# Attention features without folded weights, and block-masked keys placed by DMA, in a decoder layer on 8 cores

**Trace summary.** One profiled execution on the slowest core, in us unless ns is written; L12 is line 12 of the kernel. 1 busy time (PEld: TensorE's weight loads), 2 busy tenths in 40 slices (PEclk: granted clock), 3 DMA queues, 4 the chain that ended last, 5 costly groups with the idle time before them and its releaser, 6 DMA issues.

```text
span 132.1 us, 3541 instructions; the slowest of 8 cores (130.2 to 132.1 us)
## 1 busy us (share of the span) xinstructions
PE 114.5 (87%) x1327; PEld 97.5 (74%) x1327; DVE 90.9 (69%) x241; ACT 86.9 (66%) x182; POOL 59.7 (45%) x96
## 2 busy tenths in 40 slices
PE   7792999999994977879998899999957999999961
PEld 2230898987882954857796798999957999999930
DVE  0328366566659679899979794879886678778721
ACT  3008269999999782596588558756893566766640
POOL 8408702987048320469002001558613465566650
PEclk9996579999999999999999959999996899999997
DMA  3799950000000007200000000000000000100001
GB/s 66 174 255 309 314 193 7 0 5 0 10 0 0 5 5 242 98 0 5 0 5 0 0 0 5 2 0 0 2 5 0 0 0 5 40 0 2 5 0 40
DMA packets 2417, 5.94 MB, mean 45 GB/s; under 512 B 224, under 2 KB 1632, under 8 KB 2016
## 3 DMA queue, kind: packets, MB, share of 16 engines
q1 hardware_dynamic: 2400, 5.71, 14.8%
HBM read 5.45 MB, written 0.26 MB: 43 GB/s over the span
## 4 chain that ended last, share of the span: by engine, by line
PE 55%; DVE 21%; ACT 9%; DMA 5%; issue 4%; POOL 3%; SPq 2%; POOLq 1%; DVEq 0%; ACTq 0%
PE bank L1062 12%; PE bank L1063 11%; PE bank L1064 11%; DMA att<-att_in 5%; DVE negm L838 4%; PE bank L1068 4%; PE bank L1112 4%; DVE xn L773 3%; PE bank L1304 3%; PE bank L1238 3%; ACT KB L530 1%; DVE MM L851 1%; DVE QS L831 1%; PE bank L1131 1%; ACT HMK L524 1%
## 5 line engine op out<-in xcount | busy, mean ns | idle before, releaser
L574 ACT ACTIVATE phi<-bank,rt 128x256 f32<-128x256 f32 x34 | 16.2, 475 | 12.0 <-PE bank L1064 12.0
L439 POOL TENSOR_TENSOR KS<-expf,HMK 128x256 fp32r<-128x256 f32 x18 | 13.2, 736 | 19.6 <-ACT HMK L585 19.6
L439 POOL TENSOR_TENSOR KS<-expf,HC 128x256 fp32r<-128x256 f32 x16 | 11.9, 742 | 9.7 <-ACT HC L585 9.6
L902 DVE SCALAR_TENSOR_TENSOR upm<-bank,rt,phi 128x256 f32<-128x256 f32 x22 | 10.6, 482 | 4.6 <-ACT phi L574 4.4
L554 ACT ACTIVATE PT<-bank 128x512 f32<-128x512 f32 x16 | 8.8, 599 | 3.6 <-PE bank L1238 3.6
L413 POOL TENSOR_TENSOR GATE<-raw_gate,GATE 128x384 fp32r<-128x384 f32 (+1 forms) x6 | 5.7, 973 | 11.4 <-ACT GATE L596 11.4
L912 DVE TENSOR_TENSOR expf<-upm,bank 128x256 f32<-128x256 f32 x22 | 9.3, 422 | 2.3
L1062 PE MATMUL bank<-XTH,GATE 128*128 128x256 f32 x34 | 10.9, 319 | 0.0
L838 DVE TENSOR_REDUCE negm<-bank 128x4 f32<-128x512 f32 x16 | 10.3, 683 | 0.8 <-PE bank L1218 0.6
L530 ACT ACTIVATE KB<-KS,xat 128x512 fp32r<-128x512 f32 x16 | 10.7, 717 | 0.0
L1063 PE MATMUL bank<-XTL,GATE 128*128 128x256 f32 x34 | 9.9, 291 | 0.0
(11 more groups left out here) (179 smaller groups left out, 373.6 us busy)
## 6 DMA issues: line engine op xcount, KB each, us to landing
raw_gate<-gate_in SPq DMA_DIRECT2D x1, 1088.0 KB, 12.4
raw_up<-up_in SPq DMA_DIRECT2D x1, 1088.0 KB, 14.6
raw_gate<-down_in SPq DMA_DIRECT2D x1, 1088.0 KB, 5.0
xat<-xat_in SPq DMA_DIRECT2D x1, 775.5 KB, 8.2
fold<-fold_in SPq DMA_DIRECT2D x2, 192.0 KB, 4.7
X<-x_in SPq DMA_DIRECT2D x2, 128.0 KB, 3.9
ctxT<-ctx_in SPq DMA_DIRECT2D x1, 256.0 KB, 8.6
out<-XB SPq DMA_DIRECT2D x2, 128.0 KB, 1.8
```

The costliest lines, as they stand in the source:

```text
L439: pool.tensor_tensor(HL[n % 4], hid[n % 4], HH[n % 4].bitcast(F32), ALU.subtract).then_inc(f_hl, 1)
L574: act.activation(silu[n % 3], gu_bank[n % 2][:, 0:LW], ACT.Silu, bias=of(rt, RT, "gate_b")[:, u:u + 1]).then_inc(f_s, 1)
L902: dve.scalar_tensor_tensor(out=dst, in0=gu_bank[n % 2][:, LW:2 * LW], scalar=of(rt, RT, "up_b")[:, u:u + 1], in1=silu[n % 3], op0=ALU.add, ...
```

**Timings so far.**

| what | value |
|---|---|
| time, median of 3 runs | 136.89 us (134.28, 136.89, 137.14) |
| the profiled execution | 134.02 us, span of its slowest core 132.1 us |
| spans of the 8 cores | 130.2 to 132.1 us |
| busy, share of the span | PE 87%, VectorE (DVE) 69%, ScalarE (ACT) 66%, GpSimd (POOL) 45% |
| normalised input of lane 0 ready (end of DVE xn) | 5.98 us |
| data of lane 1 landed (start of its DVE stats) | 8.01 us |
| first feature product starts | 13.70 us |
| last feature exponential ends | 45.68 us |
| granted TensorE clock, 6 to 13.7 us, 13.7 to 20 us, 20 to 49 us | 0.83, 0.67, 1.00 of full |

**Computes.**

```python
def layer(x, ctx_512, ...):                         # x: 32 x 128 x 128, ctx_512: 32 x 128 x 64
    x = x + attn(layernorm(x))
    x = x + xattn(layernorm(x), ctx_512, ctx_512)
    x = x + ffn(layernorm(x))
    return x

def attn(x):                                        # 8 heads of 16, blocks of 32 tokens
    q, k, v = split(x @ w_qkv.T, 3)
    qp = elu(einsum('bhcsd,hdf->bhcsf', q, proj)) + 1.0      # proj: 8 x 16 x 128
    kp = elu(einsum('bhcsd,hdf->bhcsf', k, proj)) + 1.0
    kv = einsum('bhcsf,bhcsd->bhcfd', kp, v)
    z = 1.0 / (einsum('bhcsf,bhcf->bhcs', qp, kp.sum(axis=3)) + 1e-08)
    return (einsum('bhcsf,bhcfd->bhcsd', qp, kv) * z[..., None]) @ w_out.T + b_out

def xattn(q, k, v):                                 # 16 heads of 8
    qh, kh, vh = q @ Wq + bq, k @ Wk + bk, v @ Wv + bv        # then split into heads
    return softmax(qh @ kh.T / sqrt(8)) @ vh @ Wo + bo
```

**Change tried.** The folded weights go. TensorE now computes the keys and the queries of a lane with `product3`, 128 rows deep, and each head step is a `product3` of 512 columns over the 32 rows that hold two heads, with a projection that is zero for the other head. Two heads that share the 32 rows are four steps apart (HEAD_ORDER). The high and low parts of keys and queries are made by ScalarE and VectorE once per lane. The fold input is smaller (512 columns in place of 768), and one DMA loads it. The masked copies of the keys go as well: KB is zeroed once, one group by ScalarE and three by GpSimd, and 16 DMAs inside SBUF, issued by SyncE, write the four blocks of 32 rows of each group. The second lane's scale (norm_scale) moves ahead on GpSimd, and the down weights get tiles of their own. Left out of the diff: semaphore declarations and the shapes of small tiles.

```diff
@@ -49,13 +49,13 @@
 SHARED = 0
-FOLD = {"wqk": (0, 2 * D), "proj": (2 * D, 4 * NF)}
+FOLD = {"wqk": (0, 2 * D), "proj": (2 * D, 2 * NF)}
+HEAD_ORDER = [0, 2, 4, 6, 1, 3, 5, 7]
 ATT = {"wv": (0, D), "wo": (D, D), "bout": (2 * D, D)}
 XAT = {"wq": (0, STACK), "wk": (STACK, STACK), "wv": (2 * STACK, D), "wo": (2 * STACK + D, D),
        "bo": (2 * STACK + 2 * D, D), "bv": (2 * STACK + 3 * D, P), "bq": (2 * STACK + 4 * D, XG),
        "bk": (2 * STACK + 4 * D + XG, XG), "lo_q": (2 * STACK + 4 * D + 2 * XG, 1),
-       "lo_k": (2 * STACK + 4 * D + 2 * XG + 1, 1), "lo_c": (2 * STACK + 4 * D + 2 * XG + 2, 1),
-       "head": (2 * STACK + 4 * D + 2 * XG + 3, 4)}
+       "lo_k": (2 * STACK + 4 * D + 2 * XG + 1, 1), "lo_c": (2 * STACK + 4 * D + 2 * XG + 2, 1)}
 RT = {"wr": (0, E), "br": (E, E), "gate_b": (2 * E, NU), "up_b": (2 * E + NU, NU), "down_b": (2 * E + 2 * NU, 1),
       "bd": (2 * E + 2 * NU + 1, D)}
@@ -91,7 +91,7 @@
         by_query_bank = [bank[0], bank[1]]
         by_key_bank = [bank[2], bank[3]]
         out_bank = bank[4]
-        fold_bank = [bank[5], bank[6], bank[2], bank[4]]
+        kq_bank = [bank[4], bank[6]]
         proj_bank = bank[6]
         gu_bank = [bank[0], bank[1]]
         w_bank = [bank[2], bank[3]]
...
@@ -131,8 +130,8 @@
         XTL = lanes("XTL", [P, LW], F32R)
-        CH = sb("CH", [P, 2 * AH, NF], F32R)
-        CL = sb("CL", [P, 2 * AH, NF], F32R)
+        PRH = sb("PRH", [P, 2, NF], F32R)
+        PRL = sb("PRL", [P, 2, NF], F32R)
         WVH = sb("WVH", [P, D], F32R)
         WVL = sb("WVL", [P, D], F32R)
@@ -143,6 +142,7 @@
         os_flat = sb("os_flat", [P, 4 * LW])
         expf = [sb(f"expf{i}", [P, 2 * LW])[:, :] for i in range(2)] + [os_flat[:, 0:2 * LW]]
         phi = [sb(f"phi{i}", [P, 2 * LW])[:, :] for i in range(2)] + [os_flat[:, 2 * LW:4 * LW]]
+        fold = phi[0]
         PT = [sb(f"PT{i}", [P, NB, 4, P]) for i in range(XG)]
         AM = [PT[3][:, l, :, :].rearrange("p j (b s) -> p (j b s)", b=4).rearrange("p (h b s) -> p h b s", h=AH, b=NB)
@@ -171,6 +171,8 @@
         V2 = sb("V2", [P, LANES * NB * XG, 4, 32])
         HMQ = [sb(f"HMQ{i}", [P, LW], F32R) for i in range(2)]
         QS = lanes("QS", [P, XG, LW], F32R)
+        KQ = [[QS[l][:, 2 * i:2 * i + 2, :].rearrange("p g s -> p (g s)") for i in range(2)] for l in range(LANES)]
+        WQK = [HMK[:, i * 2 * D:(i + 1) * 2 * D] for i in range(2)]
         negm = [sb(f"negm{i}", [P, 4, NB]) for i in range(2)]
         MM = [sb(f"MM{i}", [P, NB, P], F32R) for i in range(2)]
...
@@ -329,20 +331,25 @@
         @block.sync
         def _(sp):
             sp.dma_start(X[0][:, :, :], x_tiles[0]).then_inc(ld_x[0], 16)
-            for half in range(2):
-                rows = slice(half * 64, half * 64 + 64)
-                sp.dma_start(fold[rows, :], fold_in[rows, :]).then_inc(ld_fold[half], 16)
-                if half == 0:
-                    sp.dma_start(consts[:, :], const_in).then_inc(ld_id, 16)
+            sp.dma_start(consts[:, :], const_in).then_inc(ld_id, 16)
+            sp.dma_start(fold[:, :], fold_in).then_inc(ld_fold, 16)
             sp.dma_start(X[1][:, :, :], x_tiles[1]).then_inc(ld_x[1], 16)
             sp.dma_start(att[:, :], att_in).then_inc(ld_att, 16)
             sp.dma_start(xat[:, :], xat_in).then_inc(ld_xat, 16)
             sp.dma_start(ctxT[:, :], ctx_in).then_inc(ld_ctx, 16)
-            for i, (dst, src) in enumerate(((raw_gate, gate_in), (raw_up, up_in), (raw_down, down_in))):
-                if i == 2:
-                    sp.dma_start(rt[:, :], rt_in).then_inc(ld_rt, 16)
-                    sp.wait_ge(gate_lo, len(CHUNKS))
-                sp.dma_start(dst[:, :, :], src).then_inc(ld_raw[i], 16)
+            sp.dma_start(raw_gate[:, :, :], gate_in).then_inc(ld_raw[0], 16)
+            sp.dma_start(raw_up[:, :, :], up_in).then_inc(ld_raw[1], 16)
+            sp.dma_start(rt[:, :], rt_in).then_inc(ld_rt, 16)
+            for gi in range(XG):
+                if gi == 0:
+                    sp.wait_ge(set_kb, XG)
+                sp.wait_ge(k_split, gi + 1)
+                for j in range(4):
+                    rows = slice(32 * j, 32 * j + 32)
+                    sp.dma_start(KB[gi][rows, :, j, :].bitcast(F32), KS[gi % 2][rows, :].bitcast(F32).rearrange("p (b k) -> p b k", k=P)
+                                 ).then_inc(kb_done[gi], 16)
+            sp.wait_ge(gate_lo, len(CHUNKS))
+            sp.dma_start(raw_down[:, :, :], down_in).then_inc(ld_raw[2], 16)
             for l in range(LANES):
                 sp.wait_ge(f_o[l], 1)
                 sp.dma_start(out_tiles[l], OST[l][:, :, :]).then_inc(st_y, 16)
@@ -374,7 +381,7 @@
             def constants():
                 pool.memset(neg_half[:, :], -0.5).then_inc(set_half, 1)
-                pool.memset(one_rows[:, :].bitcast(F32), 1.0 / P).then_inc(set_one, 1)
+                pool.memset(one_rows[:, :].bitcast(F32), 1.0 / 32).then_inc(set_one, 1)
                 pool.memset(one_cols[:, :].bitcast(F32), 1.0).then_inc(set_one, 1)
                 pool.memset(neg_one[:, :], -1.0).then_inc(set_one, 1)
@@ -386,6 +393,9 @@
                 for l in range(LANES):
                     pool.memset(WS[l][:, :, 2 * E:P].bitcast(F32), 0.0).then_inc(set_ws, 1)
+
+            def key_zeros(gi):
+                pool.memset(KB[gi][:, :, :, :].bitcast(F32), 0.0).then_inc(set_kb, 1)
             def value_columns():
...
@@ -444,8 +450,10 @@
             constants()
             value_columns()
             norm_scale(0, 0)
+            norm_scale(1, 0)
+            for gi in range(1, XG):
+                key_zeros(gi)
             residual_bias(0, 0)
-            norm_scale(1, 0)
             residual_bias(1, 0)
             low_biases()
             cross_weights_lo()
@@ -476,11 +484,20 @@
         @block.scalar
         def _(act):
-            def fold_hi(i, qk, half):
-                act.wait_ge(fold_ps, i + 1)
-                h0 = qk * AH + 4 * half
-                act.activation(CH[:, h0:h0 + 4, :], fold_bank[i][:, :].rearrange("p (h f) -> p h f", f=NF),
-                               ACT.Copy).then_inc(c_hi, 1)
+            def fold_weights_hi():
+                act.wait_ge(ld_fold, 16)
+                act.activation(WQK[0], of(fold, FOLD, "wqk"), ACT.Copy).then_inc(fold_hi, 1)
+                act.activation(PRH[:, :, :], of(fold, FOLD, "proj").rearrange("p (e f) -> p e f", e=2),
+                               ACT.Copy).then_inc(fold_hi, 1)
+
+            def keys_queries_hi(l):
+                act.wait_ge(kq_ps[l], 1)
+                act.activation(KQ[l][0], kq_bank[l][:, :], ACT.Copy).then_inc(kq_hi[l], 1)
+
+            def key_zeros(gi):
+                act.wait_ge(set_warm, 1)
+                act.activation(KB[gi][:, :, :, :], warm[:, 0:1].unsqueeze(1).unsqueeze(1).to_broadcast([P, LANES * NB, 4, P]),
+                               ACT.Copy).then_inc(set_kb, 1)
             def norm_hi(l, k):
                 act.wait_ge(xt_full[l], k + 1)
@@ -523,12 +540,6 @@
                     act.wait_ge(k_split, gi)
                 act.activation(HMK[:, :], proj_bank[:, :], ACT.Identity, scale=of(xat, XAT, "lo_k"),
                                bias=bkm[:, gi:gi + 1]).then_inc(k_hm, 1)
-
-            def keys_block(gi, j):
-
-                act.wait_ge(k_split, gi + 1)
-                act.activation(KB[gi][:, :, j, :], KS[gi % 2][:, :].bitcast(F32).rearrange("p (b k) -> p b k", k=P),
-                               ACT.Copy, scale=of(xat, XAT, "head")[:, j:j + 1]).then_inc(kb_done, 1)
             def values_x():
                 act.wait_ge(v_ps, 1)
@@ -597,12 +608,8 @@
             def down_split_hi(c):
                 act.wait_ge(ld_raw[2], 16)
-                act.wait_ge(a_feat, LANES * AH)
                 a, b = CHUNKS[c]
-                if a == SHARED:
-                    act.activation(WDS[0][:, :], raw_down[:, SHARED, :], ACT.Copy)
-                    a = 1
-                act.activation(CH[:, a - 1:b - 1, :], raw_down[:, a:b, :], ACT.Copy).then_inc(down_hi, 1)
+                act.activation(WD[0][:, a:b, :], raw_down[:, a:b, :], ACT.Copy).then_inc(down_hi, 1)
             def selector(half):
@@ -633,20 +640,20 @@
                     hidden_hi(n - 1)
+            key_zeros(0)
+            fold_weights_hi()
+            norm_hi(0, 0)
+            keys_queries_hi(0)
+            norm_hi(1, 0)
             value_weights_hi()
-            fold_hi(0, 1, 0)
-            fold_hi(1, 0, 0)
-            norm_hi(0, 0)
-            fold_hi(2, 1, 1)
+            features(0)
+            keys_queries_hi(1)
+            features(1)
             cross_weights_hi()
-            features(0)
-            norm_hi(1, 0)
-            features(1)
             features(2)
-            context_hi()
             values(0)
             values(1)
-            fold_hi(3, 0, 1)
+            context_hi()
             features(3)
             for c in range(0, 4):
                 gate_split_hi(c)
@@ -656,40 +663,24 @@
```

(148 more changed lines are left out.)

**Effect.** The edit cost 15.1% of the run time.

| | before | after |
|---|---|---|
| time, median | 136.16 us (134.28 to 137.14) | 154.47 us (154.16 to 155.01) |
| ratio, 95 % interval | | 1.1515 (1.1443 to 1.1586) |
| spans of the cores | 130.2 to 132.1 us | 148.5 to 152.8 us |
| mean granted TensorE clock of the slowest core | 0.942 | 0.750 |
| first feature product starts | 13.70 us | 16.54 us |

Some executions of a kernel are in a slower state, whatever the kernel, so the ratios are taken from the fast executions alone (the kernel before averages 134.2 us in them here, 133.3 us in the first group of experiments).

What follows compares the result with a forecast made beforehand. The prediction took TensorE to bound the feature stage; 2.0, 0.8 and 1.83 us made 4.6, less about 0.6 plus perhaps 0.5 gave 4.5 us net. From 136.89 us (lowest run 134.28) it expected 131.0 us, between 127.5 and 135.0.

Steps and rivals of the forecast that it cites:

- a head step stays at 2,048 streamed columns: Feature stage on TensorE: four matmuls instead of seven, same streamed columns, so TensorE gains little work.
- way to the other side: Zeroings delay keys, 32-row products stream slower, key DMAs hold a buffer: feature stage about 5 us longer, 140 us.
- the first feature product at 11.7 us: Start of the kernel: the new chain reaches the first feature near 11.7 instead of 13.70 us, 2.0 us earlier.
- these zeroings harmless: GpSimd at the start: three zeroings at 1.81 us delay its low parts by 5.4 us, but these have slack.
- 0.8 us for a wait of TensorE for the last folded weights: Feature stage: TensorE's wait for the last folded part, until 21.82 us, goes, saving about 0.8 us.
- 1.8 us for three masked copies of the keys on the chain at 46 us: Chain at 46 us: three masked copies on ScalarE go, saving 1.83 us.
- 0.5 us for a relieved ScalarE: Where ScalarE held up exponentials, its relief gains perhaps 0.5 us.
- 0.6 us for the added key-query products: Extra key-query products in a full TensorE take back about 0.6 us of the gain.
- the key DMAs: DMAs writing the key groups: they have slack, since a key group is needed much later.
- the limit of the feature stage: TensorE becomes the limit of the feature stage, so only part of ScalarE's relief reaches the path.

Runs made afterwards that it cites:

- the first group of experiments: Four kernels run together: the change with 128-row feature products, with later zeroings, with both, and the kernel before with the key part alone; kernel before: median 134.31 us.

**Why the prediction was wrong.**

**Main cause.** The feature products of the change fill 32 of TensorE's 128 rows, and with them the clock is granted at 1.2 GHz and not at 2.4. The changed kernel ran at a granted clock of 0.50 from about 8 to 83 us of its 152.8 us, with TensorE busy all the time from 24 to 60 us. Giving the same products 128 rows, with zero weights in the other rows and nothing saved in columns or matmuls, took the time from 154.5 to 142.7 us; done on top of moving GpSimd's zeroings away, it took 150.1 to 135.8 us. So the rows cost 11.8 to 14.3 of the 20 us. With 32 rows in the second lane alone the time was 145.1 us against 135.8, and the clock, which was 1.00 before that lane, was 0.50 in it on all eight cores. The second cause is smaller: three zeroings on GpSimd held VectorE at the start and put the first feature product back, which was worth 4.4 us. (The 11.8 us, the 4.4 us and the step from 135.8 to 145.1 us compare runs made at different times, between which the kernel before itself differed by about 1 us.)

**The step that failed first: "a head step stays at 2,048 streamed columns".** The forecast took the feature products to cost TensorE as much as before, since their columns stay the same. The count is right, four products of 512 columns against one of 512 and six of 256. But the price of a column was read from a stage in which 128-row products had the clock at 1.00. In the changed kernel products of 512 columns start 0.43 us apart; with 128 rows, at a clock of 1.00, they start 0.23 us apart. The 32 rows cost by the clock alone: at 0.50 the 128-row products started 0.43 us apart too, and at 1.00 those of 32 rows 0.23 us. Three pairs of the 16 head steps even ran side by side on different 32 rows of TensorE, which the forecast had not counted, and the stage was far longer all the same. The forecast had named slower 32-row products, together with two other delays, in its way to the other side, at 5 us for the whole feature stage and 140 us in all, with a chance of 0.07 for any loss over 2% and less than a third of the price: to the end of the last exponential the change lost 17.3 us.

The Trainium skill, page "TensorE: Matmul & The Clock Gate", Part 1, says that the clock is gated at half by default and that sustained activity releases it. The kernel before agrees: its clock went from 0.50 to 1.00 near 17.9 us, within the dense feature products that begin at 13.70 us. The changed kernel does not agree if activity is read as busy time, since TensorE was busy 10.00 of 10 us from 20 to 30 us at 0.50; there the measurement decides. The same page says in its section "Why this matters for your kernels" that a single product of 32 rows takes the time of one of 128 rows; the trace agrees at one and the same clock, with 0.23 us from start to start for both at 1.00, and 0.43 us for both at 0.50.

**The second step: the first feature product at 11.7 us.** The forecast had the features begin 2.0 us earlier than before. On the slowest core they began at 16.54 us, 2.8 us later. The chain of transposition, split and key-query product did run early: its products ended near 10.5 us. Then VectorE was held. The normalisation of lane 1, two instructions, took 5.35 us while GpSimd zeroed three key tiles in 5.29 us, side by side from 9.6 to 15.0 us, and the feature weights and the low parts stood behind it in VectorE's list. The forecast had called these zeroings harmless, because it looked only at what GpSimd itself would do later. With the zeroings moved behind that work the normalisation took 1.43 us, the first product came at 11.62 us, as forecast, and the time was 150.1 us: 4.4 us of the loss. With 128-row products in both kernels the same move gave 142.7 - 135.8 = 6.9 us. The forecast also credited 0.8 us for a wait of TensorE for the last folded weights, which ended at 21.82 us; the trace of the kernel before has TensorE idle for 0.31 us there.

The Trainium skill, page "GPSIMD Engine Reference", section "1. Specifications", lists GpSimd's SBUF interfaces as shared with VectorE, with contention for VectorE instructions of a two-port mode or with two SBUF inputs. The trace shows contention for the normalisation, which has one tile in SBUF as its input and writes SBUF: 5.35 us beside the zeroings, 0.60 without GpSimd at work. Whether it runs in a two-port mode, no run here shows. With the zeroings moved, key-query low parts and features of VectorE that read PSUM went on at 0.69 us each beside them.

**The third step: 1.8 us for three masked copies of the keys on the chain at 46 us, and 0.5 us for a relieved ScalarE.** Neither shows. With the key part alone on the kernel before (zeroings and DMAs in place of the copies), the time from the first to the fifteenth exponential went from 26.0 to 24.5 us on the slowest cores, so ScalarE was relieved. But the sixteenth exponential waits for TensorE, whose sixteenth feature product starts 5.1 us after the fifteenth with the copies and without them. From the first to the sixteenth exponential it took 28.7 to 29.2 us on the six cores whose clock stayed up, against 28.6 to 29.2 us on the three such cores of the kernel before. Behind it, on these same cores, the first of VectorE's maxima started 1.8 us after the last exponential with the copies, and 1.8 to 2.2 us without them. The sixteenth started 26.4 us after it with the copies, on the two of the three cores whose clock stayed up to there, and 26.1 to 26.5 us without them. So at most 0.4 of the 1.8 us shows. That kernel took 137.0 us, 1.028 (1.020 to 1.036) of the kernel before: its first feature product came at 15.2 to 16.9 us on seven cores, behind the zeroings, where it had been at 12.3 to 13.7 us. ScalarE's 9.9 busy of 10 us was therefore not a limit whose relief reaches the end; the order of work on TensorE, which was as full, held the stage.

**The sum.** The terms gave 4.5 us net, which is 132.4 us from 136.89 and 129.8 us from the lowest run of 134.28; the 131.0 us of the forecast lie between the two. The 0.6 us for the added key-query products were not measured by themselves.

**What was right.** Nothing waited for the key DMAs in the changed kernel by the list of waits, and these landed in 2.0 us (median of 16). The first feature product came when it was forecast, once the zeroings were out of the way. TensorE did become the limit of the feature stage, though at half the clock. What an earlier start is worth at a full clock was not measured: with the padded weights the first product was at 14.10 us on the slowest core.

**What stays open.** With 128-row products and late zeroings the kernel is still at 1.021 (1.010 to 1.032) of the kernel before. Part of it may be the experiment's own cost, 1.75 us of split weights on VectorE, and a clock that came back at 19.9 in place of 17.9 us; these were read from the trace and not measured by themselves. Why the clock fell behind the same 1.35 us wait of TensorE on five cores of the kernel before, and not on the other three, stays open. Whether the fall of the clock depends on the rows alone or on the mix with the 32-column block scores and 32-row outputs between the feature steps was not separated: these were the same in all kernels.

**What to carry to other kernels.**

A column has no fixed price on TensorE: before products are cut down to fewer rows, look whether they will make up most of a stage, because here 32-row products had as many columns to stream and ran at half the clock, and padding them with zero rows was worth 12 to 14 us. When work moves to GpSimd, look at what VectorE does between SBUF and SBUF at the same time, and put the GpSimd work beside VectorE work that reads PSUM. When ScalarE and TensorE are both full, take the first as a limit only when the second has room. And before a difference between two kernels is put down to the clock, look at all eight cores: a fall seen on one core of the new kernel can stand on five of the old one.

**What the runs showed of the hardware.**

- TensorE was busy for all of 36 us and stayed at 1.2 GHz throughout, with 32-row products as the bulk of its columns; with 128-row products of the same shape otherwise it was at 2.4 GHz from 24 to 42 us.
- A full clock fell under 32-row products on all eight cores, on two of them with no pause of TensorE above 0.45 us ahead of it.
- Products of two head steps on different 32 rows started 0.01 us apart, and the next two 0.43 us later, the distance after a single one (all at 1.2 GHz).
- At the end of a wait of TensorE of 1.34 to 1.36 us the clock fell to 0.50 for 6.8 us on five of eight cores, and stayed at 1.00 on the other three.
- With 64 rows the eight cores of one run went two ways: four had the clock at 1.00 from 20 to 28 us, four at 0.50, and all were at 0.50 from 36 to 44 us.
- Three zeroings of 128x2048 on GpSimd (5.29 us) stretched two 128x128 VectorE instructions from 0.60 to 5.35 us, nearly as long as the zeroings themselves; beside two-input work of GpSimd the same two took 1.4 us (zeroings moved away) to 1.9 us (1.94 in the kernel before, at 40 us).
